# A fused decoder layer: the tail of attention for the last batch, from output product to expert logits

## What was changed

Four edits, all for the last batch except the first:

1. The tile `LGs` is gone. `act_logits` writes each batch's logits straight into its place in `LG2`; for batches 2 and 3 the logits matmul writes into rows 64 to 127 of the bank (`logit_rows`), so that ScalarE's copy keeps its rows. The two copies ahead of the choice are gone, and the three counts are lower by two.
2. The output product of the last batch is cut by feature half: `output_half(0)` (4 matmuls) stands in the last group's slot j = 2, behind its `values` and ahead of the `shifted` of slot j = 3; `output_half(1)` (4 matmuls) stands after the last transpose of the heads. Both accumulate in banks 0 and 1, which held scores, and no longer in banks 5 and 7.
3. VectorE adds the residual of two tiles, takes their statistics, then does the same for the other two; then the four aggregations and the norm.
4. TensorE transposes the normed tiles one by one as each is written, both feature halves of a tile together; the two halves are then copied at the same time, k = 0 by ScalarE and k = 1 by VectorE.

```
-        SHIFTED, CHOSEN, TOPK = 36, 47, 53
+        SHIFTED, CHOSEN, TOPK = 34, 45, 51
...
+        def logit_rows(b):
+
+            return slice(64, P) if isinstance(b, int) and b >= 2 else slice(0, 64)
...
             slots(B - 1, dve_slot, last=True)
             divide(B - 1, NG - 1)
-            dve_do(finish)
+            for m in range(2):
+                dve.wait_ge(omm.s, omm.now(B - 1, m + 1))
+                if m == 0:
+                    dve.wait_ge(xob.s, xob.now(B - 1, 1))
+                    dve.wait_ge(x2o.s, x2o.before(B - 1, 2))
+                    dve.wait_ge(x2t.s, x2t.before(B - 1, KT))
+                pair = slice(2 * m, 2 * m + 2)
+                dve.tensor_tensor(x2b[:, pair, :], bank(m).rearrange("p (t n) -> p t n", t=2),
+                                  X[:, (B - 1) * TT + 2 * m:(B - 1) * TT + 2 * m + 2, :], ALU.add)\
+                    .then_inc(ln4.s, 1)
+                dve.wait_ge(ln4.s, ln4.now(B - 1, 3 * m + 1))
+                for t in range(2 * m, 2 * m + 2):
+                    dve.bn_stats(stats[:, t, :], x2b[:, t, :]).then_inc(ln4.s, 1)
+            dve.wait_ge(ln4.s, ln4.now(B - 1, 2 + TT))
+            for t in range(TT):
+                dve.bn_aggr(mv[:, t, :], stats[:, t, :]).then_inc(ln4.s, 1)
+            dve_norm(B - 1, 0)
+            dve.wait_ge(x2t.s, x2t.now(B - 1, KT))
+            dve.tensor_copy(x2T[:, 1, :], spare(1)).then_inc(x2e.s, 1)
...
             dve.wait_ge(lge.s, lge.now(B - 1, 1))
 
-            for a in range(2):
-                then(dve.tensor_copy(LG2[64 * a:64 * a + 64, :].rearrange("p (b n) -> p b n", b=2),
-                                     LGs[:, 2 * a:2 * a + 2, :]))
...
                 act.wait_ge(lgm.s, lgm.now(b, 1))
-                act.activation(LGs[:, b, :], spare(0)[0:64, :], ACT.Copy).then_inc(lge.s, 1)
+                at = b % 2 if isinstance(b, int) else b
+                act.activation(LG2[logit_rows(b), bass.ts(at, T)], spare(0)[logit_rows(b), :],
+                               ACT.Copy).then_inc(lge.s, 1)
...
             group_out(B - 1, NG - 1)
-            act_do(finish)
+            act_do([("heads", B - 1, 1), ("turn", B - 1, 0), ("logits", B - 1, 0)])
...
-                    mm = pe.matmul(o[0:64, :], wr_s[:, k, :], x2T[:, k, :],
+                    mm = pe.matmul(o[logit_rows(b), :], wr_s[:, k, :], x2T[:, k, :],
                                    start=(k == 0), stop=(k == KT - 1))
...
+            def output_half(k):
+
+                pe.wait_ge(o2e.s, o2e.now(B - 1, k + 1))
+                if k == 0:
+                    pe.wait_ge(mxs.s, mxs.now(B - 1, NSH * NG))
+                for m in range(2):
+                    for t in range(2):
+                        mm = pe.matmul(bank(m)[:, t * D:(t + 1) * D],
+                                       oT2[:, k, (2 * m + t) * P:(2 * m + t + 1) * P],
+                                       wo_s[:, k, :], start=(k == 0 and t == 0), stop=(k == 1),
+                                       skip_group_check=True)
+                    if k == 1:
+                        mm.then_inc(omm.s, 1)
...
                 pe_do(steps[3])
+                if then is None and j == TT - 2:
+                    output_half(0)
...
             slots(B - 1, pe_slot, last=True)
             heads_out(B - 1, NG - 1)
-            pe_do(finish)
+            pe_heads(B - 1, 1)
+            output_half(1)
+            o = [take(k, x2e, x2e.now(B - 1, KT)) for k in range(KT)]
+            for t in range(TT):
+                pe.wait_ge(ln4.s, ln4.now(B - 1, 2 + 2 * TT + t + 1))
+                for k in range(KT):
+                    mm = pe.transpose(o[k][:, t * P:(t + 1) * P], x2b[:, t, k * P:(k + 1) * P],
+                                      ident[:])
+                    if t == TT - 1:
+                        mm.then_inc(x2t.s, 1)
+            pe_logits(B - 1, 0)
```

More of the change, by code:

```diff
@@ L241, in build @@
         x2T = aT
-        LGs = sb("LGs", [64, B, T])
         assert NPC * KT * T // 2 + KT * T <= W1C
@@ L467, in build @@
         late = [(name, 0, k) for *_, name, k, ahead in IN_TIME if name == "value" and ahead > 0]
-        finish = [(name, B - 1, k) for *_, name, k, ahead in IN_TIME if ahead < 0]
         block = stack.enter_context(nc.Block())
```

## The computation

```
out = out.transpose(0, 2, 1, 3).reshape(B, S, D_MODEL)      # heads side by side
x   = _layernorm(x + out @ wo_w.T + wo_b)                   # B=4, S=512, D=256
logits = xf @ Wr.T                                          # 2048 tokens x 48 experts
vals, idx = jax.lax.top_k(logits.T, cap)                    # over all 2048 tokens
w = jax.nn.softmax(vals, axis=-1)
xg = xf[idx]                                                # gather, then the expert MLPs
```

## The kernel as it stood

| | us |
|---|---|
| median of 3 runs | 717.75 (717.19 to 718.52) |
| the profiled execution's own time | 715.91 |
| span of its trace | 713.8 |

### Profiler output for the unedited kernel

The page is one execution under the profiler, slowest core; times in us unless marked ns, Lnnn a source line. Parts: engine busy times, 40 slices in busy tenths (PEclk is TensorE's granted clock), DMA queues, the critical chain, the costliest instruction groups (busy, mean ns, idle before and its releaser), DMA issues.

```text
span 713.8 us, 11692 instructions
## 1 busy us (share of the span) xinstructions
PE 595.8 (83%) x3966; PEld 346.4 (49%) x3966; DVE 361.1 (51%) x791; ACT 276.8 (39%) x456; POOL 193.0 (27%) x251
## 2 busy tenths in 40 slices
PE   3799999999979888999999988720099999999945
PEld 2557667574845445565555554310045545545522
DVE  4673534143166765675687565159623334334435
ACT  3142241404127655667666566110033333333203
POOL 2251403131121131122123223010134444443224
PEclk9899999999969999999999999865589999999976
DMA  7794000010522322152233461048069999998755
GB/s 238 253 377 154 2 0 0 0 60 1 169 77 79 133 87 91 63 187 78 75 105 132 148 191 74 0 170 371 7 212 382 396 398 394 404 397 289 185 165 217
DMA packets 41159, 120.69 MB, mean 169 GB/s; under 512 B 3697, under 2 KB 25889, under 8 KB 38049
## 3 DMA queue, kind: packets, MB, share of 16 engines
q1 hardware_dynamic: 35536, 113.17, 43.1%
q0 software_dynamic: 4608, 6.29, 4.3%
q10 hardware_dynamic: 976, 0.73, 0.4%
HBM read 96.07 MB, written 22.02 MB: 165 GB/s over the span
## 4 chain that ended last, share of the span: by engine, by line
PE 70%; DVE 13%; issue 5%; ACT 5%; DMA 5%; POOL 1%; SPq 0%; ACTq 0%; DVEq 0%; POOLq 0%
PE PS L1824 12%; PE PS L1534 7%; PE PS L1543 6%; PE PS L1687 5%; PE PS L1618 4%; PE PS L1700 4%; PE PS L1856 4%; PE PS L1659 4%; PE PS L1837 3%; DVE Mx L1022 3%; PE PS L1505 2%; PE PS L1610 2%; PE PS L1522 2%; PE PS L1850 2%; PE PS L1655 2%
## 5 line engine op out<-in xcount | busy, mean ns | idle before, releaser
L1022 DVE TENSOR_REDUCE Mx<-PS 128x1 f32<-128x384 f32 (+3 forms) x176 | 102.9, 635 | 53.0 <-PE PS L1659 52.6
L1371 ACT ACTIVATE arena<-PS 128x512 f32<-128x512 f32 (+1 forms) x176 | 90.7, 560 | 46.5 <-PE PS L1687 45.0
L742 POOL TENSOR_SCALAR_AFFINE_SELECT arena<-arena 128x512 f32<-128x512 f32 x64 | 40.8, 637 | 178.9 <-ACT arena L1371 178.9
L1687 PE MATMUL PS<-arena 99*128 99x512 bf16 (+3 forms) x256 | 62.9, 308 | 11.6 <-ACT arena L1371 9.5
L1659 PE MATMUL PS<-arena 96*128 96x128 bf16 (+3 forms) x256 | 63.5, 307 | 0.0
L1534 PE MATMUL PS<-arena 128*128 128x512 f32 x128 | 56.1, 593 | 3.2 <-ACT arena L1286 1.6
L1543 PE MATMUL PS<-arena 128*128 128x256 f32 x256 | 55.9, 379 | 0.0
L1443 ACT ACTIVATE X<-X 128x512 f32<-128x512 f32 x48 | 29.4, 630 | 62.0 <-DVE X L1192 62.0
L1543 PEld LDWEIGHTS PS<-arena 128*128 128x128 f32 x256 | 48.6, 190 | 6.6
L1185 DVE COPY X<-PS 128x512 f32<-128x512 f32 x24 | 16.6, 692 | 68.9 <-PE PS L1824 68.9
L1700 PE MATMUL PS<-arena 128*32 128x128 f32 (+3 forms) x512 | 48.5, 449 | 1.1 <-POOL arena L742 1.0
(11 more groups left out here) (205 smaller groups left out, 1013.4 us busy)
## 6 DMA issues: line engine op xcount, KB each, us to landing
ring_a<-experts SPq DMA_DIRECT2D x12, 2048.0 KB, 15.8
arena<-experts SPq DMA_DIRECT2D x12, 2048.0 KB, 17.6
ring_a<-experts SPq DMA_DIRECT2D x12, 512.0 KB, 12.2
sums<-zrow SPq DMA_DIRECT2D x3, 2048.0 KB, 20.4
arena<-pieces SPq DMA_DIRECT2D x32, 192.0 KB
arena<-experts SPq DMA_DIRECT2D x12, 512.0 KB, 14.3
arena<-pieces SPq DMA_DIRECT2D x32, 128.0 KB
pieces<-arena SPq DMA_DIRECT2D x4, 768.0 KB, 3.7
```

Source lines behind the costliest of these rows:

```text
L742: pool.affine_select(out=pb[j % 2][:, :, 0:P], in_=pb[j % 2][:, :, 0:P], compare_op=ALU.is_ge, fill=0.0, base=0, pattern=[[0, GH], [1, P]] ...
L1022: dve.tensor_reduce(Mx[:, g % 2, i, heads[0]:heads[-1] + 1], bank(score_banks[(g * NSH + u) % 3])[:, 0:len(heads) * w] .rearrange("p (h n) ...
L1371: act.activation(pb[j % 2][:, heads[0]:heads[-1] + 1, 0:w], bank(exp_banks[(g * NSH + n) % 2])[:, 0:len(heads) * w] .rearrange("p (h n) -> ...
L1687: mm = pe.matmul(bank(exp_banks[(g * NSH + n) % 2])[:, a * w:(a + 1) * w], KTs[0:SX, g * GH + h, j * P:(j + 1) * P], QTs[0:SX, g * GH + h, ...
```

## A guess before measuring

The serial path from attention's last slots to the first `max` was taken as the bound, with the experts at TensorE's pace behind it. +0.35 - 0.7 - 1.05 + 0.1 + 0 - 1.56 = -2.86 us gave 714.9, range 712.6 to 717.3.

## Measured

Change in run time: -0.44%.

| | before | after |
|---|---|---|
| median, 20 runs each | 717.47 us (712.33 to 720.40) | 712.62 us (708.86 to 717.90) |
| ratio | | 0.9956, interval 0.9934 to 0.9977 |
| profiled execution: time, span | 715.91, 713.8 | 716.54, 714.4 |

What follows compares the result with a forecast made beforehand.

Steps and rivals of the forecast that it cites:

- Early half: 8 records of output product between `values` and `shifted` delay everything behind by their own length: +1.74 us at full clock.
- Heads' transposes: Four records in the last batch slide behind the clock's fall and run at the low level: +0.35 us (0 to +0.35).
- Late half: After the heads' transposes, the remaining 8 records of output product, 3.40 us at the low level, replace 5.14: -1.74 us.
- Additions and statistics: After the output product, the first addition with two statistics fits beside TensorE: -0.7 us (ends -0.75 and 0).
- Transposes by tile: Under the norm, the 8 transposes start once the first tile is written: -1.05 us (ends -1.7 and -0.5).
- Copies: After the tile transposes, both copies start together and VectorE's is the later: +0.1 us (0 to +0.2).
- Logits: The last batch's two matmuls, 3.38 us, taken as all at the low level, stay unchanged: 0, end -1.7 us.
- No `LGs`: The two VectorE copies ahead of the first `max` go, nothing takes their place: -1.56 us (ends -1.56 and -1.3).
- the level did not return sooner for the logits: Rival: full clock returns during the logits or late half, -1.3 us more, -4.2 in all, 713.6 us; chance 0.16.
- the early half met full clock: Rival: early half meets the low level, +3.40 for +1.74, total -1.2, 716.6 us; chance 0.18, shared with other poor ends.
- the slower case: Low clock holds longer in the first experts, up to +2.9 us, 720.7, or any loss over 1.44; chance 0.08.
- the sign chosen: First `max` of the choice at about 473.3 us, not 476.16; the prediction is wrong if less than 1.4 us sooner.

Runs made afterwards that it cites:

- e4: Changed kernel with the early half of the output product issued twice, one traced run: 24.56 us from `values` of slot 1 to the first `max` (the tail).
- a2: The changed kernel again, third profile, timed on another chip: tail 23.53 us, time 0.9958 of the kernel before, median 713.83 us.
- a0: The changed kernel once more, for a second profile, one traced run: tail 23.58 us.
- e3: The changed kernel with the early half's four matmuls put into TensorE's own waits: time 0.9894 of the kernel before, tail 20.45 us.
- e5: The changed kernel with the last batch's four row statistics behind both additions, one traced run: tail 23.94 us.
- e0: The kernel before, unchanged, for a second profile: tail 27.20 us.

## Looking back

### Why the prediction was right, and which of its terms were off

The forecast was 2.86 us off the path; the tail lost 2.89 between the two first traces and 3.2 on the mean, the time 3.2. The median came out less well: 712.62 against the 714.9 forecast, 0.02 us inside the stated 712.6 to 717.3. That it is inside is luck, as executions of one program lie 8 to 9 us apart. By its own steps, from the two first traces:

- **Early half**, +1.74: 1.92 (453.63 to 455.55). It stood on the path in full, as e4 shows; `shifted` then gave 0.10 back.
- **Heads' transposes**, +0.35: missed. They took 0.64 us, as before, at full clock. I had carried the clock's fall over from the old trace, where it was at 456.5; in this one it came at 461, behind them. It was the same in a2 (0.64), and a0 shows 0.70. The step that failed is that the fall stays where it was while the work slides behind it: with the early half ahead the clock fell later in every trace, and the 1.10 that these transposes took in three of the four traces without it did not come about.
- **Late half**, -1.74: 5.12 became 3.55, -1.57, at the low level nearly to its end as said; 3.79 and 3.80 in a0 and a2. The 3.40 of the prediction was no price of the low level alone: by the earlier trace rows the clock rose in 459.5:460.0, within those 8 records. Wholly at the low level they take the 3.8 of a0 and a2. That bursts with waits between them run cold is the rule of the Trainium skill (page "TensorE: Matmul & The Clock Gate", section "Loop structure matters more than you think"). The late half agrees with it in these three traces, and e3 shows its other side: with the waits filled the same matmuls took 1.99. The heads' transposes, also between waits, did not run cold in them.
- **Additions and statistics**, -0.7: -0.88 (2.82 to 1.94), of which e5 gives 0.65 to the pairing and the rest to two hand-overs that went with the helper. When the late half ran at full clock (e3), 0.52 was lost again, where the prediction had 0.66.
- **Transposes by tile**, -1.05: 3.42 became 2.51 from the start of the norm to the last transpose, -0.91. The first transpose started 0.55 us after the norm's start and not 0.39. **Copies**, +0.1: 0.68 became 0.86, +0.18; VectorE's copy was the price expected, but it waited 0.14 before TensorE went on.
- **Logits**, 0: +0.02. The 3.38 was not all at the low level either, as the earlier trace rows have full clock in 473.5:474.0; at the low level alone they take 3.66 (a0, a2). **No `LGs`**, -1.56: -1.56.

The terms as measured add up to 1.92 - 0.10 + 0 - 1.57 - 0.88 - 0.91 + 0.18 + 0.02 - 1.56 = -2.90. That it came within 0.04 us of the forecast is luck: the misses were small but of both signs, and 0.35 too much for the heads cancelled 0.35 too little for the two halves (+1.92 and -1.57 where the forecast had +1.74 and -1.74). Of the rivals none came about: the level did not return sooner for the logits, the early half met full clock in all three traces, and the experts' first product took 5.74, 5.12 and 3.58 us in the three against 4.94, so at most 0.8 was lost, far from the 2.86 that the slower case needed.

What was badly sized is the scatter. I read 1.3 us from three runs. Twenty runs lie 8 us apart, and by the traces most of that arises ahead of the tail (its start scatters by 7 us, its length by 1.3), where I had not looked. It does not touch the difference, but it does touch the chances and the sign chosen: a single pair of runs could easily have shown the opposite sign, as the two profiled ones did, and the first `max` came 0.29 us sooner where 2.9 was to be read.

### What to carry to other kernels

A piece of work that is moved ahead in an in-order queue costs its full length unless it lands in a wait: here the early half gave at most some tenths between two busy steps and 2.9 us more when its four matmuls were dropped into the waits of 0.8 to 1 us that the same chain already had, 1.8 by the order and 1.1 by the clock. A copy that only changes layout, between the producer's copy and the consumer, is a cheap thing to remove, since it is on the path for its whole length (1.56 us here). And a gain below the scatter of a kernel is read over a stretch that both traces share, from the last untouched step to the first, not from two spans.

### What the runs showed of the hardware that I had not expected

- The place at which TensorE's clock falls moves between executions of the same program: in this tail it was at 456.5 in the first trace before and at 451.5 in e0, and the tail differed by 1.3 us for it (5.14 and 5.66 us for the same 16 records, 0.64 and 1.10 for the same four transposes).
- Where the clock fell went with the early half: 4.0 to 6.2 us behind the start of the tail without one, 7.7 to 8.4 with it in one piece, 9.8 with it twice (e4), 11.3 to 11.5 with its four matmuls spread over the waits. Thirteen traces show no overlap between these groups. Spread, the late half took 1.99 us and not 3.55, of which about 1.1 reached the path.
- In the first trace after, the late start is seen in the first batch: 24 transfers issued by SP one behind another took 36.96 us there, and 33.2 to 35.4 in the twelve others. The times of one program's executions range over 1.1% (before) and 1.3% (after).
